# A mixed attention and expert layer on eight cores: smaller first pieces for the own tokens, a held-back load queue, and a new place for the up products

## The chip, the cores and the metric

The kernel runs on the 8 cores of one Trainium2 chip. The metric is the device time of the slowest core in microseconds (us). The cores do not exchange data inside the kernel: each computes the output of its own 1,024 tokens and one further row.

## What is computed

The input x has 8 sequences of 1,024 tokens with 256 features. After a layer norm, three things are added to x: a linear-attention branch (per feature a decayed running sum over the tokens, then an RMS norm and a product with `o_w`), a shared feed-forward network, and a routed one in which each token picks 2 of 8 experts.

```python
xn = _layernorm(x, axis=-1)
S = lam * S + kh[..., None] * v_t; o_t = einsum('hd,bhdv->bhv', qh, S)     # scan over the tokens
attn = (o * rsqrt(mean(o * o) + EPS) * norm_weight) @ o_w.T
scores = softmax(xn @ w_gate.T); topk_idx, weights = two groups, then two experts of 8
h = silu(grouped_mm(routed_in, w1)) * grouped_mm(routed_in, w3)
shared = silu(xn @ sw1.T) * (xn @ sw3.T) @ sw2.T
out = shared.at[topk_idx].add(grouped_mm(h, w2)); return x + attn + out
```

The rows that the experts are given are sorted by expert, so where a token's expert row falls depends on the routing of all 8,192 tokens; each core therefore routes all of them. The reference adds the routed outputs at row numbers that are expert numbers, so they touch only the first eight rows: core c adds them up for one row.

## The kernel before, in words

The order of work is written out by hand, one list per engine; there is no planner. Semaphores tie the lists together, and an engine that meets an unfulfilled wait holds all that is queued behind it.

**Loads.** SyncE (SP) issues the own tokens in four parts of two 128-token tiles, 256 KB each (`own`, L261), with the up weights (`wup`, 512 KB, L260) between the second and third, and then all other tokens in seven pieces of 1 MB (`xt`, L263), already transposed by the host. ScalarE (ACT) issues the small ones: parameters, identity, one row, the constants (`cst`, L339).

**Head.** For each part, VectorE (DVE) takes mean and variance (`layer_norm`, L486 to L492), GpSimd (POOL) the inverse root (L302), ACT and DVE one tile each of the normalizing (`xn`, L383 and L727), and TensorE (PE) transposes (L859). Two parts make one group of 512 tokens: the transposes of both fill two PSUM banks, and only then ACT copies them to `xnt` (L347). With `xnt` PE computes the four up products of the shared network, `up_part(i, m, n)` (L868): group i, half m, n = 0 gate and n = 1 up. DVE runs the decayed sums (`scan`, L501) and their squares (`e_squares`, L536 and L539).

**Routing.** For pieces 1 to 7 of `xt`, PE computes the logits (`route_x`, L880) and, from squares that ACT makes (`squares`, L355), the second moments (`route_squares`, L880). `route_own` (L889) does it for the own tokens and `route_mean_squares` (L896) adds the squares of the sums. These go to one bank, in two batches: batch 0 is own tokens and pieces 1 to 3. ACT copies the bank (`copy_logits`, L367), PE transposes it (L918), DVE makes the softmax arguments (L575 to L604), ACT the exponentials (`router_exp`, L372), and DVE scores, ranks and row places (L611 to L717). Batch 1 follows in the same way.

**Tail.** PE adds up the counts of both batches (L1049), DVE makes from them the row weights (`ws`, L803 to L814), PE transposes these (L1078), gathers (L1094) and reduces (L1109), with what is left of the output products (L925) between, and ends in one row (L1059).

## Time and profile before

| | us |
|---|---|
| median of 3 runs | 78.15 (78.11 to 78.59) |
| the profiled execution | 78.31 |
| its span, core 3 (the slowest) | 76.5 |
| spans of the 8 cores | 75.4 to 76.5 |
| PE busy / DVE busy / ACT busy / POOL busy in that span | 71.2 / 59.2 / 47.6 / 9.7 |

The span runs from the first to the last instruction of one core; 1.8 us of the profiled time lie around it. The granted TensorE clock is at its full level in all of the span. A row of the timeline gives start, duration, engine, line and operation, and in brackets how long the engine had been idle before it and what ended the idle time. In such a row x4 of a product in f32 are two products, since each is recorded twice.

### The profile page before, as it was taken

What the parts mean: (1) busy time and instruction counts of PE and PEld (TensorE: products, weight loads), DVE (VectorE), ACT (ScalarE), POOL (GpSimd) and SP (SyncE); (2) the same over time, 40 slices, a digit from 0 to 9 for tenths busy, and PEclk for the clock granted to TensorE, in tenths of its full rate; (3) what the DMA queues carried; (4) which work ended last, traced back from release to release, by engine and by line L of the source; (5) the groups of instructions that cost most, each with busy time, mean ns of one, the idle gap of its engine ahead of it and who ended that gap; (6) DMA issues with size and microseconds to landing.
All of it is one profiled execution on the core that took longest, in us unless ns stands there. A gap on an engine that the chain in (4) does not pass through costs nothing.

```text
span 76.5 us, 1901 instructions; the slowest of 8 cores (75.4 to 76.5 us)
## 1 busy us (share of the span) xinstructions
PE 71.2 (93%) x744; PEld 46.1 (60%) x744; DVE 59.2 (77%) x197; ACT 47.6 (62%) x69; POOL 9.7 (13%) x30
## 2 busy tenths in 40 slices
PE   3999896999999999999999999999799999999970
PEld 3999742636553453534453887358486777767750
DVE  2076767899999588699999999999989998982210
ACT  0296655399992959949493759835546644769200
POOL 6017227400000003500000200000700000000000
PEclk9999999999999999999999999999999999999999
DMA  1899999999999899830999894000000024032100
GB/s 13 248 195 276 319 305 276 306 353 351 381 304 347 308 317 349 291 116 11 302 246 296 233 385 173 17 0 0 0 9 4 0 102 172 0 137 107 39 9 1
DMA packets 4681, 13.96 MB, mean 182 GB/s; under 512 B 568, under 2 KB 832, under 8 KB 4544
## 3 DMA queue, kind: packets, MB, share of 16 engines
q1 hardware_dynamic: 4216, 13.63, 55.9%
q10 hardware_dynamic: 456, 0.21, 1.3%
q8 instruction: 6, 0.10, 0.6%
q14 instruction: 3, 0.02, 0.1%
HBM read 12.79 MB, written 1.05 MB: 181 GB/s over the span
## 4 chain that ended last, share of the span: by engine, by line
PE 75%; DMA 10%; POOL 3%; ACT 3%; DVE 2%; SPq 2%; issue 1%; POOLq 0%; DVEq 0%
PE pair L925 18%; PE pair L880 17%; PE pair L868 16%; DMA own<-x_own 10%; PE pair L1109 6%; PE pair L1094 4%; PE pair L1078 3%; PE pair L1036 2%; PE pair L1059 2%; PE pair L948 2%; ACT xn L383 1%; PE pair L859 1%; PE pair L889 1%; PE pair L918 1%; SPq L261 1%
## 5 line engine op out<-in xcount | busy, mean ns | idle before, releaser
L868 PE MATMUL pair<-xnt,wup 128*128 128x512 f32 x32 | 15.9, 611 | 0.0
L469 ACT ACTIVATE xt<-pair 128x1024 f32<-128x1024 f32 (+1 forms) x9 | 8.1, 929 | 3.9 <-PE pair L1094 3.9
L948 PE MATMUL pair<-ones 128*128 128x128 f32 x48 | 8.5, 335 | 1.3 <-DVE ones_b L722 1.3
L948 PEld LDWEIGHTS pair<-ones 128*128 128x128 f32 x48 | 7.6, 243 | 1.5 <-DVE ones_b L722 1.3
L355 ACT ACTIVATE sq_b<-xt 128x2048 f32<-128x2048 f32 x4 | 7.6, 1908 | 1.1 <-DMA xt<-x_t 1.0
L925 PE MATMUL pair<-wdn,xn 128*128 128x256 f32 x32 | 8.1, 392 | 0.0
L925 PE MATMUL pair<-wo,e_sb 128*128 128x256 f32 x32 | 8.0, 389 | 0.0
L868 PEld LDWEIGHTS pair<-xnt,wup 128*128 128x128 f32 x32 | 5.3, 190 | 4.6 <-issue 4.3
L880 PE MATMUL pair<-xt,wgx 128*32 128x256 f32 x112 | 7.4, 382 | 0.0
L925 PEld LDWEIGHTS pair<-wdn,xn 128*128 128x128 f32 x32 | 5.7, 189 | 1.7 <-issue 0.8
L925 PEld LDWEIGHTS pair<-wo,e_sb 128*128 128x128 f32 x32 | 5.7, 190 | 1.1 <-ACT xt L423 0.2
L355 ACT ACTIVATE sq<-xt 128x2048 f32<-128x2048 f32 x3 | 5.7, 1909 | 0.8 <-DMA xt<-x_t 0.8
L486 DVE BATCH_NORM_STATS2 stats<-own 128x6 f32<-128x256 f32 x8 | 3.0, 418 | 3.7 <-DMA own<-x_own 3.7
L880 PEld LDWEIGHTS pair<-xt,wgx 128*32 128x32 f32 x112 | 3.3, 109 | 3.4 <-issue 1.5
L1109 PE MATMUL pair<-xt,ws 128*32 128x128 f32 x128 | 4.9, 278 | 0.0
L383 ACT ACTIVATE xn<-own,shift,rstd 128x256 f32<-128x256 f32 x5 | 2.9, 597 | 2.9 <-POOL shift L305 2.9
L880 PE MATMUL pair<-sq_b,wsq 128*32 128x256 f32 x64 | 4.2, 380 | 0.0
L1094 PE MATMUL pair<-a_blk,ws_tr_sb 64*128 64x256 f32 x32 | 3.7, 322 | 0.0
L1109 PEld LDWEIGHTS pair<-xt,ws 128*32 128x32 f32 x128 | 3.1, 109 | 1.1 <-issue 0.3
L859 PE MATMUL pair<-ident,xn 128*128 128x128 f32 x16 | 2.5, 281 | 1.2 <-ACT xn L383 1.2
L317 POOL TENSOR_TENSOR rms<-rms,power 128x8 f32<-128x8 f32 x1 | 1.6, 1633 | 15.7 <-DVE rms L543 15.7
L428 ACT ACTIVATE xt<-pair 128x512 f32<-128x512 f32 x3 | 1.8, 598 | 2.9 <-PE pair L925 2.9
(182 smaller groups left out, 127.6 us busy)
## 6 DMA issues: line engine op xcount, KB each, us to landing
xt<-x_t SPq DMA_DIRECT2D x7, 1024.0 KB, 17.7
xt<-w SPq DMA_DIRECT2D x4, 512.0 KB, 8.2
own<-x_own SPq DMA_DIRECT2D x4, 256.0 KB, 5.8
sq<-w SPq DMA_DIRECT2D x1, 1024.0 KB, 12.7
out_own<-own SPq DMA_DIRECT2D x4, 256.0 KB
wup<-w_up SPq DMA_DIRECT2D x1, 512.0 KB, 7.6
wdn<-w_down SPq DMA_DIRECT2D x1, 256.0 KB, 21.4
wo<-w_o SPq DMA_DIRECT2D x1, 256.0 KB, 18.8
```

The source lines that it names most:

```text
L355: A.activation(sq_of[a][:, :, h * HALF:h * HALF + HALF], xt[:, :, HALF * j:HALF * j + HALF], ACT.Square).then_inc(sq_ready, 1)
L383: A.activation(xn[:, n, :], own[:, n, :], ACT.Identity, bias=shift[:, n:n + 1], scale=rstd[:, n:n + 1]).then_inc(xn_ready[i], 1)
L469: A.activation(s_rows[:, n % ROW_BUFS, part], z[n % 2][:, part], ACT.Silu).then_inc(row_act_ready, 1)
L486: V.bn_stats(stats[:, t, :], own[:, t, :]).then_inc(stat_step, 1)
L859: last = T.transpose(tp[i // 2][k][:, (at + t) * P:(at + t + 1) * P], xn[:, OT * i + t, k * P:(k + 1) * P], ident)
L868: last = T.matmul(up[i][2 * m + n], wup[:, k, cols], xnt[:, i, k, :], start=(k == 0), stop=(k == KC - 1))
L880: last = T.matmul(to[:, halves, :], w[:, SLOT * slot:SLOT * slot + SLOT], groups[:, c, halves, :], start=(start and j == 0), stop=(stop an ...
L925: last = T.matmul(bank_of[:, t * DIM:(t + 1) * DIM], rows_of(t, k), w[:, k, :], start=(k == 0), stop=(k == KC - 1))
L948: T.matmul(bank[6][:, 0:P], ones[:, :], ones[:, :], start=True, stop=True)
L1078: last = T.transpose(p_wst[:, j * P:(j + 1) * P], ws[:, t:t + 4, :].rearrange("p t r -> p (t r)"), ident)
L1094: last = T.matmul(z[n % 2][:, u * TILE + j * DIM:u * TILE + (j + 1) * DIM], ws_t[q][rows_u, at * P:(at + 1) * P], a_blk[rows_u, :, :].rear ...
L1109: last = T.matmul(p_acc[SLOT * c:SLOT * c + SLOT, :], ws[:, 8 * n + j, :], s_rows[:, n % ROW_BUFS, at * HID:(at + 1) * HID], start=(n == 0 ...
```

## The change

- The transposes of each part of two tiles go to a bank of their own (`tp[i]`), and `copy_x(i)` copies both halves of the features of one part in one instruction of 512 columns. `xnt_ready` counts parts.
- The first product of the up weights is made in two halves of 256 tokens, one behind each of the first two copies. The second product (`up_part(0, 0, 1)`) stands whole ahead of the transposes of part 2; before, half of it stood there, and the small product `p_qk` was ahead of it.
- SP waits for the first own part (`own_in[0]`) before it issues own part 2 and all that is behind it. The load of the constants moves from ACT's list to SP's, behind own part 3.
- DVE copies the gate mean before the statistics of the row, not between parts 2 and 3, and runs `scan(0)` before the small parameter work.
- At the end of batch 0, PE does half of `up_part(0, 1, 1)` before `route_x(3)`, and `route_squares(3)` behind `route_mean_squares`. ACT copies the logits before the silu `silu(0, 1)`.
- Three of the products on ones with which PE passes the time in the head are left out (two of the first 14, one of the three behind the transposes of part 1).

```diff
--- before.py
+++ after.py
@@ -22,7 +22,7 @@
...
 LN_EPS, RMS_EPS = 1e-5, 1e-6
-CLOCK_PRODUCTS = 14
+CLOCK_PRODUCTS = 12
 ACT_PAIRS = 3
...
@@ -43,7 +43,7 @@
...
 OWN_TILES = NT * TT
-QK_SETUP, TOP_SETUP, C_SETUP = 1, 4, 7
+TOP_SETUP = 4
 
...
@@ -191,12 +191,12 @@
...
         bank = [pairs[i // 2][:, (i % 2) * 512:(i % 2 + 1) * 512] for i in range(8)]
-        tp = [[bank[0], bank[1]], [bank[2], bank[3]]]
+        tp = [bank[i].rearrange("p (k n) -> p k n", k=KC) for i in range(OWN_PARTS)]
 
...
         l_bank = bank[7]
-        p_qk, p_wg, p_row = bank[6][:, 0:KC], bank[5][:, 0:EO], bank[2][:, 0:KC * E]
+        p_qk, p_wg, p_row = bank[0][:, 0:KC], bank[5][:, 0:EO], bank[2][:, 0:KC * E]
         lt = [bank[0], bank[1]]
...
@@ -258,7 +258,9 @@
...
                     sp.dma_start(wup[:, :, :], w_up.rearrange("p (k n) -> p k n", k=KC)).then_inc(up_in, 16)
+                    sp.wait_ge(own_in[0], 16)
                 sp.dma_start(own[:, OT * i:OT * i + OT, :], x_ov[i]).then_inc(own_in[i], 16)
+            sp.dma_start(cst[:, :], consts).then_inc(cst_in, 16)
             for i, (at, n) in enumerate(PIECES):
...
@@ -336,15 +338,14 @@
...
             act.dma_start(row[:, :], x_row).then_inc(row_in, 16)
-            act.dma_start(cst[:, :], consts).then_inc(cst_in, 16)
             act.wait_ge(zeros_set, 8)
...
             def copy_x(i):
-                for k in range(KC):
-                    act.wait_ge(tp_ready, 2 * i + k + 1)
-                    A.activation(xnt[:, i, k, :], tp[i][k], ACT.Copy).then_inc(xnt_ready, 1)
+                at = OT * P * (i % 2)
+                act.wait_ge(tp_ready, i + 1)
+                A.activation(xnt[:, i // 2, :, at:at + OT * P], tp[i], ACT.Copy).then_inc(xnt_ready, 1)
 
...
@@ -386,18 +387,20 @@
...
             copy_x(0)
+            copy_x(1)
             act.wait_ge(row_step, 6)
...
             normalize(3, [0])
-            copy_x(1)
+            copy_x(2)
+            copy_x(3)
             squares(1)
...
             squares(3)
+            copy_logits(0)
             silu(0, 1)
-            copy_logits(0)
             squares(4)
...
@@ -496,7 +499,7 @@
...
                 for k in range(KC):
-                    dve.wait_ge(xnt_ready, 2 * i + k + 1)
+                    dve.wait_ge(xnt_ready, 2 * i + 2)
                     start = e_sb[:, k, TILE * i - 1:TILE * i] if i else 0.0
...
@@ -736,6 +739,8 @@
...
             done(V.reciprocal(lam[:, :], lam[:, :]))
+            dve.wait_ge(gate_mean, 1)
+            done(V.tensor_copy(top[:, 0:EO], p_wg))
             dve.wait_ge(row_in, 16)
...
@@ -744,21 +749,19 @@
...
             layer_norm(2)
+            layer_norm(3)
             dve.wait_ge(zeros_set, 4)
-            dve.wait_ge(gate_mean, 1)
-            done(V.tensor_copy(top[:, 0:EO], p_wg))
-            layer_norm(3)
             for k in range(KC):
...
             normalize(3, [1])
+            scan(0)
             dve.wait_ge(qk_sum, 1)
...
             V.tensor_tensor(o_scale[:, :], c_col[:, :], par[:, S_NW:S_NW + KC], ALU.mult).then_inc(params, 1)
-            scan(0)
             scan(1)
...
@@ -852,22 +855,19 @@
...
             def transposes(i):
-                at = OT * (i % 2)
                 pe.wait_ge(xn_ready[i], OT)
...
                     for t in range(OT):
-                        last = T.transpose(tp[i // 2][k][:, (at + t) * P:(at + t + 1) * P],
-                                           xn[:, OT * i + t, k * P:(k + 1) * P], ident)
-                    if at:
-                        last.then_inc(tp_ready, 1)
-
-            def up_part(i, m, n, parts=range(KC)):
+                        last = T.transpose(tp[i][:, k, t * P:(t + 1) * P], xn[:, OT * i + t, k * P:(k + 1) * P], ident)
+                last.then_inc(tp_ready, 1)
+
+            def up_part(i, m, n, parts=range(KC), tokens=slice(0, TILE)):
 
...
                 for k in parts:
-                    last = T.matmul(up[i][2 * m + n], wup[:, k, cols], xnt[:, i, k, :], start=(k == 0),
+                    last = T.matmul(up[i][2 * m + n][:, tokens], wup[:, k, cols], xnt[:, i, k, tokens], start=(k == 0),
                                     stop=(k == KC - 1))
-                if k == KC - 1:
+                if k == KC - 1 and tokens.stop == TILE:
                     last.then_inc(up_ready, 1)
...
@@ -894,7 +894,7 @@
...
                     last = T.matmul(l_bank[SLOT * c:SLOT * c + SLOT, 0:SUB], wsq[:, STAT_AT:STAT_AT + SLOT],
-                                    e_sq[:, 0, SUB * c:SUB * c + SUB], start=False, stop=True)
+                                    e_sq[:, 0, SUB * c:SUB * c + SUB], start=False, stop=False)
                 last.then_inc(ms_routed, 1)
...
@@ -958,21 +958,18 @@
...
             transposes(1)
-            keep_clock(3)
+            keep_clock(2)
             pe.wait_ge(up_in, 16)
             pe.wait_ge(xnt_ready, 1)
-            up_part(0, 0, 0, [0])
+            up_part(0, 0, 0, tokens=slice(0, TILE // 2))
             pe.wait_ge(xnt_ready, 2)
-            up_part(0, 0, 0, [1])
+            up_part(0, 0, 0, tokens=slice(TILE // 2, TILE))
+            pe.wait_ge(setup, TOP_SETUP)
+            up_part(0, 0, 1)
+            transposes(2)
             pe.wait_ge(cst_in, 16)
-            pe.wait_ge(setup, QK_SETUP)
             T.matmul(p_qk, heads, qk[:, :], start=True, stop=True).then_inc(qk_sum, 1)
-            pe.wait_ge(setup, TOP_SETUP)
-            up_part(0, 0, 1, [0])
-            transposes(2)
-            up_part(0, 0, 1, [1])
             transposes(3)
-            pe.wait_ge(setup, C_SETUP)
             up_part(0, 1, 0)
...
@@ -984,12 +981,12 @@
...
             route_squares(2)
+            up_part(0, 1, 1, [0])
             route_x(3)
-            route_squares(3)
             route_mean_squares()
-            up_part(0, 1, 1, [0])
+            route_squares(3, stop=True)
+            up_part(0, 1, 1, [1])
             route_transposes(0)
-            up_part(0, 1, 1, [1])
             route_x(4, start=True)
...```

SP's list of loads, `own` and `xt` tokens, `wup` the up weights, `cst` the constants. Before:

```order
L261 DMA own<-x_own 128x512 x2
L260 DMA wup<-w_up 128x1024
L261 DMA own<-x_own 128x512 x2
L263 DMA xt<-x_t 128x2x1024 x7
L264 DMA wdn<-w_down 128x512
L265 DMA wo<-w_o 128x512
```

and now:

```order
L262 DMA own<-x_own 128x512 x2
L260 DMA wup<-w_up 128x1024
L262 DMA own<-x_own 128x512 [waits own_in0]
L262 DMA own<-x_own 128x512
L263 DMA cst<-consts 128x221
L265 DMA xt<-x_t 128x2x1024 x7
L266 DMA wdn<-w_down 128x512
L267 DMA wo<-w_o 128x512
```

The two first parts and the up weights are issued as before; ten loads stand behind the new wait.

ACT's list from the squares of piece 1 to the exponentials of batch 0 (`l_sb` is the copy of the logits, `xn<-pair` a silu, `sq` and `sq_b` the squares). Before:

```order
L355 ACTIVATE sq<-xt 128x2x1024 [waits xt_in0]
L355 ACTIVATE sq_b<-xt 128x2x1024 [waits xt_in1]
L360 ACTIVATE xn<-pair 128x512 [waits up_ready]
L355 ACTIVATE sq_b<-xt 128x2x1024 [waits xt_in2]
L360 ACTIVATE xn<-pair 128x512 [waits up_ready]
L367 ACTIVATE l_sb<-pair 128x512 [waits ms_routed,sq_routed,x_routed]
L355 ACTIVATE sq<-xt 128x2x1024 [waits xt_in3,sq_routed]
L355 ACTIVATE sq<-xt 128x2x1024 [waits xt_in4,sq_routed]
L372 ACT_TABLE_LOAD
L372 ACTIVATE prob<-prob 128x288 [waits scaled]
```

and now:

```order
L356 ACTIVATE sq<-xt 128x2x1024 [waits xt_in0]
L356 ACTIVATE sq_b<-xt 128x2x1024 [waits xt_in1]
L361 ACTIVATE xn<-pair 128x512 [waits up_ready]
L356 ACTIVATE sq_b<-xt 128x2x1024 [waits xt_in2]
L368 ACTIVATE l_sb<-pair 128x512 [waits ms_routed,sq_routed,x_routed]
L361 ACTIVATE xn<-pair 128x512 [waits up_ready]
L356 ACTIVATE sq<-xt 128x2x1024 [waits xt_in3,sq_routed]
L356 ACTIVATE sq<-xt 128x2x1024 [waits xt_in4,sq_routed]
L373 ACT_TABLE_LOAD
L373 ACTIVATE prob<-prob 128x288 [waits scaled]
```

The second silu and the copy of the logits have changed places; the exponentials stand behind the squares of piece 5 in both.

PE's list at the end of batch 0 (`wgx` the logits' products, `wsq` those of the squares, `xt,wsq` at L896 the mean squares, `l_sb` the transposes of the logits). Before:

```order
L880 MATMUL pair<-xt,wgx 32x256 x8
L880 MATMUL pair<-sq_b,wsq 32x256 x8
L880 MATMUL pair<-xt,wgx 32x256 x8
L880 MATMUL pair<-sq_b,wsq 32x256 x8
L896 MATMUL pair<-xt,wsq 32x256 x4
L868 MATMUL pair<-xnt,wup 128x512
L918 MATMUL pair<-ident,l_sb 128x128 x4
L868 MATMUL pair<-xnt,wup 128x512
```

and now:

```order
L880 MATMUL pair<-xt,wgx 32x256 x8
L880 MATMUL pair<-sq_b,wsq 32x256 x8
L868 MATMUL pair<-xnt,wup 128x512
L880 MATMUL pair<-xt,wgx 32x256 x8
L896 MATMUL pair<-xt,wsq 32x256 x4
L880 MATMUL pair<-sq_b,wsq 32x256 x8
L868 MATMUL pair<-xnt,wup 128x512
L918 MATMUL pair<-ident,l_sb 128x128 x4
```

The products of the squares of piece 3 have moved behind the mean squares, and one half of the up product ahead of piece 3.

## Rows read from the trace of the kernel before

**Rows 1.** Cores: span and mean granted clock.

```profile
core 3: 76.5 us, clock 1.000
core 5: 76.3 us, clock 1.000
```

**Rows 2.** Chain of waits, core 3: start us, us, what.

```profile
2.10 7.91 DMA own<-x_own
...
58.01 0.65 PE pair L1078 x4
```

**Rows 3.** Timeline of PE, core 3, head to tail.

```profile
13.57 0.66 PE L859 MATMUL pair<-ident,xn 128*128 128x128 f32 x4 [0.82 <-ACT xn L383]
...
17.17 1.07 PE L889 MATMUL pair<-xnt,wgx 128*32 128x256 f32 x16
...
22.73 1.05 PE L880 MATMUL pair<-sq_b,wsq 128*32 128x256 f32 x16
23.59 0.63 PE L896 MATMUL pair<-xt,wsq 128*32 128x256 f32 x8
```

**Rows 4.** Timeline of DVE, core 3, from the scores of batch 0 to the row weights.

```profile
31.25 0.42 DVE L611 TENSOR_REDUCE total<-prob 128x32 f32<-128x256 f32 x1 [0.79 <-ACT prob L372]
...
57.66 0.28 DVE L814 TENSOR_TENSOR ws<-hot,row_wl 128x128 f32<-128x128 f32 x1
```

**Rows 5.** Windows, core 3: stretch, length, busy by engine (count), clock, DMA share, GB/s.

```profile
31.25:57.94 26.69, 26.30 (x226) 16.27 (x218) 25.14 (x94) 17.12 (x34) 2.37 (x6) 1.00 0.46 142
...
1.50:4.12 2.62, 2.62 (x13) 2.62 (x14) 0.00 (x0) 0.75 (x1) 0.36 (x4) 1.00 1.04 228
4.12:5.36 1.24, 1.24 (x9) 1.24 (x9) 1.15 (x6) 1.21 (x3) 0.00 (x0) 1.00 0.77 148
...
17.50:27.50 10.00, 10.00 (x150) 5.20 (x146) 8.90 (x21) 7.80 (x7) 0.00 (x0) 1.00 0.97 329
```

**Rows 6.** Timeline of ACT, core 3, from the second silu to the exponentials.

```profile
22.34 0.58 ACT L360 ACTIVATE xn<-pair 128x512 f32<-128x512 f32 x1
24.38 0.60 ACT L367 ACTIVATE l_sb<-pair 128x512 f32<-128x512 f32 x1 [1.46 <-PE pair L896]
24.87 1.90 ACT L355 ACTIVATE sq<-xt 128x2048 f32<-128x2048 f32 x1
27.55 1.91 ACT L355 ACTIVATE sq<-xt 128x2048 f32<-128x2048 f32 x1 [0.78 <-DMA xt<-x_t]
...
30.78 0.44 ACT L372 ACTIVATE prob<-prob 128x288 f32<-128x288 f32 x1
```

**Rows 7.** DMA issues, core 3: size of each, us from issue to landing.

```profile
own<-x_own SPq DMA_DIRECT2D x1, 256.0 KB, 3.4
...
xt<-x_t SPq DMA_DIRECT2D x1, 1024.0 KB, 20.7
```

**Rows 8.** Timeline of DVE, core 3, own part 0 to the transposed logits.

```profile
4.14 0.75 DVE L486 BATCH_NORM_STATS2 stats<-own 128x6 f32<-128x256 f32 x2 [2.88 <-DMA own<-x_own]
...
9.10 0.13 DVE L745 TENSOR_SCALAR row_neg<-row_mv 8x1 f32<-8x1 f32 x1
10.04 0.75 DVE L486 BATCH_NORM_STATS2 stats<-own 128x6 f32<-128x256 f32 x2 [0.81 <-DMA own<-x_own]
...
11.25 0.16 DVE L749 COPY top<-pair 128x9 f32<-128x9 f32 x1
...
22.31 1.23 DVE L539 TENSOR_TENSOR xt<-xt 128x1024 f32<-128x1024 f32 x1
...
25.76 0.19 DVE L575 COPY newton_t<-pair 128x32 f32<-128x32 f32 x1 [0.76 <-PE pair L918]
```

**Rows 9.** Timelines of DVE and ACT, core 5.

```profile
6.61 0.75 DVE L486 BATCH_NORM_STATS2 stats<-own 128x6 f32<-128x256 f32 x2 [1.34 <-DMA own<-x_own]
...
10.40 0.73 DVE L486 BATCH_NORM_STATS2 stats<-own 128x6 f32<-128x256 f32 x2
...
24.73 0.60 ACT L367 ACTIVATE l_sb<-pair 128x512 f32<-128x512 f32 x1 [1.59 <-PE pair L896]
```

## The prediction

> **What bounds the kernel now.** I read the cores first: core 3 is the slowest, at the full clock, and core 5 is 0.2 behind it [rows 1], so I argue on core 3 and check core 5. The chain of waits names TensorE nearly all the way from own part 2, issued at 2.10 and landed at 10.0, to the end [rows 2]. That reads as if whatever TensorE gains in the head comes out at the end. PE's own row agrees as far as it goes: it sat idle for 0.82 before the transposes of part 2 [rows 3].
>
> The other engines say otherwise. DVE waited 0.79 for the exponentials of batch 0, began its scores at 31.25 and ended the first row weights at 57.94 (57.66 + 0.28) [rows 4]. In these 26.69 it is busy for 25.14, in 94 instructions, the rest being the short gaps between dependent ones [rows 5]. PE's transposes of these weights start at 58.01 [rows 2], 0.07 later. So here two chains tie, and a PE that comes earlier would only wait for DVE. ACT's rows say what starts DVE's chain: the exponentials (30.78 to 31.22) stand behind the squares of piece 5, which began at 27.55 after 0.78 of waiting for that piece's load [rows 6]. **The bound is therefore: landing of piece 5, squares, table load and exponentials (31.25 - 27.55 = 3.70), DVE (26.69), and from there to the end of the span 76.5 - 57.94 = 18.56.** The end is the start of the squares of piece 5 plus 48.95. The window 31.25:57.94 is untouched by the change, and so is all behind it.
>
> **The change, part by part.** So only what moves the start of the squares of piece 5 counts. It is the later of two times.
>
> (a) *The landing of piece 5*, 27.5 on core 3. Before it stand all own parts, the up weights, the constants and four pieces; the same bytes stand before it now. From 17.5 to 27.5 the load engines are full (DMA share 0.97, 329 GB/s) [rows 5]. What can change is the filling at the start. The new wait ends when part 0 has landed, 4.1 (DVE begins it at 4.14) [rows 8], so part 2 is issued at about 4.15 in place of 2.10: 2.05 later. In front of it stand parts 0 and 1 and the up weights, 1.05 MB, besides the small loads. From 1.50 to 4.12 at 228 GB/s, 0.60 MB moved, and to 5.36 another 0.18 [rows 5]: 0.78 MB, and part of that belonged to loads that are now held back. At 5.36 some 0.27 MB or more would thus still be ahead, about 1 us of work at the rates seen. Bounds: later by 2.05 if the engines have nothing else; earlier by what the thin stretch 4.12:5.36 loses against the full rate, (329 - 148) x 1.24 = 0.22 MB or 0.68 us, if the crowd of queued loads was its cause. I take 0, since the work ahead covers the hold-back.
>
> (b) *ACT's list before it.* Call S the start of DVE's statistics of part 2 (10.04) [rows 8]. The copy of the logits began at 24.38 [rows 6], S + 14.34; on core 5 it is 24.73 - 10.40 = 14.33 [rows 9]. So this stretch is rigid and is DVE's: the squares of the sums end at 23.54 (22.31 + 1.23) [rows 8] and PE's mean squares start at 23.59 [rows 3]. Now DVE has one step less behind S (the gate mean's copy: 11.25 to the next at 11.45, 0.2), and PE has the squares of piece 3 behind the mean squares, 23.59 - 22.73 = 0.86 [rows 3]. The copy of the logits begins at S + 14.34 - 0.2 + 0.86 = S + 15.0. Then ACT has 0.49 to the next start, now the silu (0.58) and the squares of piece 4 (1.90) [rows 6]: the squares of piece 5 can begin at S + 17.97. Before, the silu was done in an idle stretch (it began at 22.34, and 1.46 of idle time followed) [rows 6]; now it stands on the path. With S = 10.04 this is 28.0, 0.46 later than before: **this reordering loses unless S comes forward by 0.5**, to 9.58.
>
> How far does S come? Two things set it. One is DVE's own list: from 4.14 to 9.23 (9.10 + 0.13) it was busy with parts 0 and 1 and the row [rows 8], and the gate mean's copy (0.2) is added there, so S is not before 9.43 unless part 0 lands earlier. The other is the landing of part 2. Part 0 took 3.4 from its issue [rows 7], part 2 7.91 [rows 2]; from 4.15 these give 7.6 and 12.1. Nearest is the view by bytes: what stands in front of part 2 is the same as before less the constants, and fewer bytes behind compete with it while it waits, so a little before 10.0. I take 9.5: squares of piece 5 at 27.5 by both (a) and (b).
>
> (c) *PE's head.* One more product of 512 columns ahead of the transposes of part 2 fills the 0.82 of idle time, and the copies by parts let the first product start sooner. PE reaches the own routing (17.17 before [rows 3]) some 0.8 earlier, counted from S, and waits about 0.6 for the mean squares: worth nothing behind 57.94. The fewer products on ones cost nothing: PE there waits for loads. The split product has the same columns, each copy is 512 columns as before. The wait for the constants ahead of the transposes of part 3 is hidden if they land before about 13.5; issued at about 5 they have 8.5 us. SP has only loads behind its new wait; nobody but those who wait for the loads sees it.
>
> The sum: 27.55 + 48.95 = 76.5, no change. The profiled execution took 78.31 for that span and stands 0.16 above the median, so I forecast **78.2**.
>
> A rule of the Trainium skill speaks against the change. The rows show that part 2 was issued early and landed 7.91 later with the engines busy all that time [rows 2, 5], so being early bought it a place in a queue. The Trainium skill, "DMA: Bandwidth & Descriptors", section "Rules for kernel authors", says to issue a DMA early and wait late, as the fixed setup cost then overlaps. By that rule the later loads would be late by the hold-back, the upper bound of (a), and rival 3 is what it would do here.
>
> **Rivals.**
>
> 1. *The first loads gain room* (0.22). Parts 0 and 1 and then all pieces come earlier, and the thin stretch fills. For it: on core 5 DVE sat idle 1.34 for part 1 until 6.61 [rows 9], while that part had been issued next to part 0. Then piece 5 comes up to 0.68 earlier and S up to 0.7 or more: 77.4 to 77.9. Against it: the rate is also thin when less is queued.
> 2. *A late part on the new ACT path* (0.16). If on one core part 1 stays as late as on core 5, then S = 10.40 + 0.2 = 10.6, the squares of piece 5 begin at 28.6 and the span is 77.5: 79.2. It decides from S = 9.6; milder cases give 78.4 to 78.9. At its worst (part 2 at 12.1) it is 80.7.
> 3. *The load engines run dry* (0.12). The held-back loads leave a hole between the up weights and part 2. The end moves with piece 5, one for one: 78.5 to 80.3. It decides as soon as the hole exceeds a few tenths.
> 4. *The hold-back does nothing to the order of landings* (0.10): part 2 still lands at 10.0, S = 10.04, and the order of (b) costs 0.46: 78.6.
>
> The forecast case has 0.40.
>
> **How the numbers follow.** A measurement of this kernel tells about 1% (0.78) from no change. Faster by more needs piece 5 before 26.8 and S before 8.8 on every core: 0.13, all from rival 1. Slower by more: 0.09 from rival 3, 0.07 from rival 2, 0.02 from rival 4: 0.18. The rest, 0.69, is within. The range is 77.4 to 79.2: the lower end is the best of rival 1, the upper the core 5 case of rival 2 and the first half of rival 3.
>
> **What would show it.** In the profile after: the squares of piece 5 still wait for their load, or begin right behind those of piece 4; DVE's scores start 3.7 after that and the row weights end 26.7 later; the copy of the logits begins 15.0 behind S; PE now waits a microsecond or so for the picks or the weights of batch 1 and not in the head; part 2 lands between 9 and 10. Wrong would be: a piece 5 at another time (a), a DVE that begins part 2 before 9 or after 10 (b), or a window from scores to row weights that is no longer 26.7.

## The result: 1% slower, and the profile after

The change measured 79.17 us (median of six runs, 78.99 to 80.61) against 78.29 for the kernel before in the same session: a ratio of 1.0107, 95% interval 1.0075 to 1.0139. Two later measurements gave 1.0073 [1.0035, 1.0112] and 1.0085 [1.0056, 1.0114]. So the change costs 0.6 to 0.9 us. The time lies within the forecast range, 0.03 below its upper end; the forecast of no change does not hold, and the cause below is not the one that was given the largest chance. The ratios are formed without executions more than 1.5% above the fastest of their kernel, and this also leaves out some at the full clock with one late core, so the experiments give all executions at the full clock beside them.

The profile shown is that of the second measurement (the profiled execution took 79.44 us for a span of 77.6), since the first profile has one core with a load of `xt` that came very late; it is used below for that. From the page, then three of the eight cores:

```profile
span 77.6 us, 1895 instructions; the slowest of 8 cores (76.3 to 77.6 us)
PE 70.4 (91%) x742; PEld 46.2 (60%) x742; DVE 59.0 (76%) x197; ACT 47.5 (61%) x69; POOL 9.6 (12%) x30
```

```profile
core 1: 76.3 us, clock 1.000
core 3: 77.6 us, clock 1.000
core 4: 76.8 us, clock 1.000
```

Cores 0, 2, 5, 6 and 7 have 76.4, 76.4, 76.4, 76.7 and 76.6; the time is made by core 3 alone. [rows 1] have the same picture with a smaller distance. What is late on core 3 stands at the head of its chain of waits (start us, us, what):

```profile
1.17 5.88 DMA own<-x_own
7.07 0.76 DVE stats L489 x2
...
59.32 0.46 PE pair L1075 x4
```

In [rows 2] the chain began with own part 2. Now it begins with own part 1, the second load of all, issued at 1.17 and landed at 7.05. The timeline of DVE on this core (start, us, engine, line, operation, out<-in, shape, count, idle time before and its releaser):

```profile
4.22 0.75 DVE L489 BATCH_NORM_STATS2 stats<-own 128x6 f32<-128x256 f32 x2 [2.95 <-DMA own<-x_own]
...
7.07 0.75 DVE L489 BATCH_NORM_STATS2 stats<-own 128x6 f32<-128x256 f32 x2 [1.54 <-DMA own<-x_own]
...
11.01 0.13 DVE L750 TENSOR_SCALAR row_neg<-row_mv 8x1 f32<-8x1 f32 x1
11.07 0.73 DVE L489 BATCH_NORM_STATS2 stats<-own 128x6 f32<-128x256 f32 x2
...
22.98 1.23 DVE L542 TENSOR_TENSOR xt<-xt 128x1024 f32<-128x1024 f32 x1
...
32.42 0.42 DVE L614 TENSOR_REDUCE total<-prob 128x32 f32<-128x256 f32 x1 [0.34 <-ACT prob L373]
...
58.78 0.28 DVE L817 TENSOR_TENSOR ws<-hot,row_wl 128x128 f32<-128x128 f32 x1
```

Part 1 keeps DVE waiting for 1.54, its list from there to part 2 takes 4.00, and part 2 begins at S = 11.07 with no wait of its own. So S is set by the landing of part 1. From the scores to the end of the first row weights it is 59.06 - 32.42 = 26.64, against 26.69 in [rows 4] and [rows 5]:

```profile
17.50:27.50 10.00, 10.00 (x136) 4.99 (x139) 8.00 (x17) 6.64 (x7) 0.00 (x0) 1.00 1.02 329
32.42:59.06 26.64, 26.18 (x234) 16.64 (x222) 25.09 (x94) 17.22 (x34) 2.71 (x6) 1.00 0.47 141
```

(The windows: stretch, length, busy us and count of PE, weight load, DVE, ACT and POOL, clock, DMA share, GB/s.) DVE runs the same 94 instructions in it, and the load engines move the same 329 GB/s before it. The difference is in ACT's row between S and the scores, to be read against [rows 6]:

```profile
25.95 0.60 ACT L368 ACTIVATE l_sb<-pair 128x512 f32<-128x512 f32 x1 [3.11 <-PE pair L880]
26.45 0.59 ACT L361 ACTIVATE xn<-pair 128x512 f32<-128x512 f32 x1
26.93 3.71 ACT L356 ACTIVATE sq<-xt 128x2048 f32<-128x2048 f32 x2
30.66 1.28 ACT L373 ACT_TABLE_LOAD   x1
31.95 0.44 ACT L373 ACTIVATE prob<-prob 128x288 f32<-128x288 f32 x1
```

The copy of the logits waits 3.11 for PE, idle time into which nothing may move. The silu stands behind it, and the squares of pieces 4 and 5 run as one block of 3.71, with no wait for a load between them. It looks so on all eight cores in all three profiles of the change. The load of piece 5, for which [rows 6] show ACT waiting, holds nothing up any more. PE's row says who the copy waits for:

```profile
24.36 0.61 PE L896 MATMUL pair<-xt,wsq 128*32 128x256 f32 x8
24.79 1.05 PE L880 MATMUL pair<-sq_b,wsq 128*32 128x256 f32 x16
...
28.89 1.07 PE L880 MATMUL pair<-sq,wsq 128*32 128x256 f32 x16 [0.56 <-ACT sq L356]
...
56.74 0.43 PE L1056 MATMUL pair<-wdn,row_ht 128*32 128x64 f32 x16 [0.46 <-POOL row_en L332]
...
59.16 0.62 PE L1075 MATMUL pair<-ident,ws 128*128 128x128 f32 x4
```

The mean squares (L896) start 0.15 after DVE's squares of the sums (24.21), then come the squares of piece 3, and the copy starts behind those. PE's transposes of the row weights (L1075) start 0.10 after the weights.

Between S and the end this chain has no slack on such a core, so its span is a sum: S + 14.88 (copy) + 0.98 (squares of pieces 4 and 5 begin) + 5.49 (scores) + 26.64 + 0.10 + 18.44 = **S + 66.5**. It gives 77.6 for core 3 and, with S = 9.80 and 10.26, 76.3 and 76.8 for cores 1 and 4. On cores 0 and 2, with S near 9.0, ACT's squares of piece 3 begin only at 21.5, when that piece has landed, and both cores end at 76.4: an early S is stopped by a load there. I call an end that a load sets, and that an earlier S can't better, a floor. The kernel before has another constant and another such floor, and the experiments measure both.

### The profile page after: what moved, and what is told of

Same layout as the page of the kernel before. It is cut to its first block, busy times and chain, and to the rows that moved or that the text cites. A ratio compares the mean times of both kernels' runs of the same rounds, so it can differ in the third digit from the quotient of the medians.

```text
span 78.7 us, 1895 instructions; the slowest of 8 cores (75.5 to 78.7 us)
## 1 busy us (share of the span) xinstructions
PE 71.2 (90%) x742; PEld 46.6 (59%) x742; DVE 58.9 (75%) x197; ACT 47.8 (61%) x69; POOL 9.6 (12%) x30
## 3 DMA queue, kind: packets, MB, share of 16 engines
HBM read 12.79 MB, written 1.05 MB: 176 GB/s over the span
## 4 chain that ended last, share of the span: by engine, by line
PE 57%; DMA 26%; ACT 7%; SPq 3%; issue 2%; POOL 2%; POOLq 0%; DVE 0%; ACTq 0%; DVEq 0%
DMA xt<-x_t 21%; PE pair L925 17%; PE pair L880 10%; PE pair L868 9%; PE pair L1106 6%; DMA own<-x_own 5%; PE pair L1091 4%; PE pair L1075 2%; ACT sq_b L356 2%; PE pair L1033 2%; ACT sq L356 2%; PE pair L1056 2%; SPq L265 2%; PE pair L948 2%; SPq L262 1%
## 5 line engine op out<-in xcount | busy, mean ns | idle before, releaser
L868 PE MATMUL pair<-xnt,wup 128*128 128x512 f32 (+1 forms) x36 | 15.6, 560 | 0.0
L356 ACT ACTIVATE sq_b<-xt 128x2048 f32<-128x2048 f32 x4 | 7.6, 1910 | 4.4 <-DMA xt<-x_t 4.4
L868 PEld LDWEIGHTS pair<-xnt,wup 128*128 128x128 f32 x36 | 6.2, 190 | 5.1 <-issue 4.9
L880 PE MATMUL pair<-xt,wgx 128*32 128x256 f32 x112 | 7.4, 382 | 1.3 <-DMA xt<-x_t 1.3
L880 PEld LDWEIGHTS pair<-xt,wgx 128*32 128x32 f32 x112 | 3.2, 109 | 4.8 <-DMA xt<-x_t 2.1
L489 DVE BATCH_NORM_STATS2 stats<-own 128x6 f32<-128x256 f32 x8 | 3.0, 413 | 3.7 <-DMA own<-x_own 3.7
L356 ACT ACTIVATE sq<-xt 128x2048 f32<-128x2048 f32 x3 | 5.6, 1910 | 0.0
L880 PE MATMUL pair<-sq_b,wsq 128*32 128x256 f32 x64 | 4.2, 382 | 0.4 <-ACT sq_b L356 0.4
L880 PE MATMUL pair<-sq,wsq 128*32 128x256 f32 x48 | 3.2, 381 | 0.6 <-ACT sq L356 0.6
L304 POOL TENSOR_TENSOR rstd<-var_eps,power 128x2 f32<-128x2 f32 x4 | 2.9, 721 | 5.4 <-DVE neg_mean L495 5.4
## 6 DMA issues: line engine op xcount, KB each, us to landing
xt<-x_t SPq DMA_DIRECT2D x7, 1024.0 KB, 18.1
own<-x_own SPq DMA_DIRECT2D x4, 256.0 KB, 4.3
sq<-w SPq DMA_DIRECT2D x1, 1024.0 KB, 11.0
out_own<-own SPq DMA_DIRECT2D x4, 256.0 KB
wdn<-w_down SPq DMA_DIRECT2D x1, 256.0 KB, 21.7
wo<-w_o SPq DMA_DIRECT2D x1, 256.0 KB, 18.4
```

The costliest lines, as they stand in the source:

```text
L304: G.tensor_tensor(rstd[:, at], var_eps[:, at], power[:, :].to_broadcast([P, OT]), ALU.pow)\
L356: A.activation(sq_of[a][:, :, h * HALF:h * HALF + HALF], xt[:, :, HALF * j:HALF * j + HALF], ACT.Square).then_inc(sq_ready, 1)
L489: V.bn_stats(stats[:, t, :], own[:, t, :]).then_inc(stat_step, 1)
L868: last = T.matmul(up[i][2 * m + n][:, tokens], wup[:, k, cols], xnt[:, i, k, tokens], start=(k == 0), stop=(k == KC - 1))
L880: last = T.matmul(to[:, halves, :], w[:, SLOT * slot:SLOT * slot + SLOT], groups[:, c, halves, :], start=(start and j == 0), stop=(stop an ...
```

## The experiments

Two theories. **Order**: the new order of batch 0 on PE and ACT lengthens the chain from S; before, where ACT waited for the load of piece 5 in any case, a somewhat later S cost nothing, and this shelter is gone. **Hold-back**: the loads issued later disturb the landings. Every kernel is set against the kernel before in its own session. The columns in us and the number of executions are those in which all cores had the full clock; "slowest" is the mean over them of the slowest core's span, and brackets give the same for the kernel before. The mean core, the standard deviation (sd) and the last column go over every core at the full clock, also where another core of the same execution was not.

| session | kernel | ratio, 95% | executions | median (before) | slowest (before) | mean core (before) | sd of cores (before) | cores over 78.0 |
|---|---|---|---|---|---|---|---|---|
| 1 | the change | 1.0073, 1.0035 to 1.0112 | 9 | 79.44 (78.78) | 77.64 (76.97) | 76.70 (76.44) | 0.59 (0.35) | 4 of 93 |
| 1 | change without the wait | 1.0070, 1.0023 to 1.0117 | 6 | 79.07 | 77.30 | 76.68 | 0.44 | 0 of 93 |
| 1 | change, old order | 1.0121, 1.0065 to 1.0177 | 1 | 79.53 | 77.70 | 76.58 | 0.62 | 1 of 39 |
| 1 | order alone | 1.0126, 1.0076 to 1.0177 | 6 | 79.77 | 77.98 | 77.29 | 0.50 | 2 of 48 |
| 2 | before, once more | 0.9997, 0.9960 to 1.0034 | 8 | 78.75 (78.93) | 77.01 (77.07) | 76.43 (76.36) | 0.39 (0.42) | 0 of 77 |
| 2 | wait alone | 1.0017, 0.9976 to 1.0058 | 10 | 79.34 | 77.63 | 76.59 | 0.57 | 4 of 94 |
| 3 | the change | 1.0085, 1.0056 to 1.0114 | 10 | 79.02 (78.32) | 77.18 (76.54) | 76.38 (75.93) | 0.57 (0.40) | 0 of 80 |
| 3 | head, old products on ones | 1.0018, 0.9983 to 1.0053 | 11 | 78.68 | 76.70 | 75.86 | 0.49 | 0 of 88 |
| 3 | before, exponentials earlier | 0.9991, 0.9963 to 1.0019 | 12 | 78.18 | 76.46 | 75.80 | 0.40 | 0 of 96 |
| 3 | that head, exponentials earlier | 0.9998, 0.9966 to 1.0030 | 12 | 78.29 | 76.47 | 75.73 | 0.46 | 0 of 96 |

Of the kernel before, none of 632 cores in the three sessions was over 78.0.

**The change once more, and the kernel before once more.** No edit in either.

> The change once more, for a profile without the disturbance of the first and for its time beside the others. All theories: 79.1 to 79.2, some 0.9 above the kernel before; the copy of the logits begins 14.9 behind S (DVE's start on own part 2) on every core, the squares of piece 5 begin right behind those of piece 4, and the scores 26.7 before the row weights.

> The kernel before once more, for a profile of it on the same chip as its neighbours. All theories: the same time as the kernel before; on each core the copy of the logits at S + 14.3; piece 5 lands at 26 to 28, and the squares of piece 5 begin at the later of that and 2.2 to 2.4 behind the copy of the logits.

The kernel before against itself agrees within 0.4%, so the loss is real. In session 1 the mean core of the change loses 0.26 and the slowest core 0.67, so more than half of the loss is a wider spread; in session 3 it is 0.45 of 0.64, and less than a third is spread.

The repeat of the kernel before holds a core with nearly the S of core 3 above. Its rows (core 2; DVE, then ACT, then PE):

```profile
10.99 0.73 DVE L486 BATCH_NORM_STATS2 stats<-own 128x6 f32<-128x256 f32 x2
...
31.32 0.41 DVE L611 TENSOR_REDUCE total<-prob 128x32 f32<-128x256 f32 x1
...
57.84 0.28 DVE L814 TENSOR_TENSOR ws<-hot,row_wl 128x128 f32<-128x128 f32 x1
```

```profile
25.31 0.60 ACT L367 ACTIVATE l_sb<-pair 128x512 f32<-128x512 f32 x1 [1.58 <-PE pair L896]
25.81 3.70 ACT L355 ACTIVATE sq<-xt 128x2048 f32<-128x2048 f32 x2
```

```profile
58.46 0.60 PE L1078 MATMUL pair<-ident,ws 128*128 128x128 f32 x4
```

Here S is 10.99, the copy comes 14.32 behind it, and the span is 76.9 = S + 65.9. Against core 3 of the change: S +0.08, the stretch to the copy +0.56, ACT's stretch to its squares +0.48 (0.98 against 0.50), from there to the scores -0.02, from the scores to the end of the row weights -0.16 (26.64 against 26.80), and -0.24 at the transposes, where PE was 0.34 behind the weights and is now 0.10 behind: together +0.7, which is 77.6 - 76.9. The floor of the kernel before is the landing of piece 5: [rows 6] give 27.55 + 48.95 = 76.5. It holds up to S = 76.5 - 65.9 = 10.6. In no profile of the change is this floor touched (the lower one that piece 3 sets is), and S + 66.5 passes 76.5 from S = 10.0. Where piece 5 lands as late as in [rows 6], an S between these two was free before and is paid one for one now, and a later one costs 0.6 more than it did. This floor differs from core to core: over the 16 cores of the two profiles of the kernel before, piece 5 landed between 26.1 and 27.5, and core 5 of [rows 9], with S = 10.40, ended at 76.3 = S + 65.9 without waiting for it. At the mean landings of 26.7 and 27.0 the floor is 75.6 to 76.0, which S + 66.5 passes from S = 9.1 to 9.5. So the mean core pays too.

**The order alone** (before, with the new order of batch 0):

```diff
-            silu(0, 1)
             copy_logits(0)
+            silu(0, 1)
...
+            up_part(0, 1, 1, [0])
             route_x(3)
-            route_squares(3)
             route_mean_squares()
-            up_part(0, 1, 1, [0])
-            route_transposes(0)
+            route_squares(3, stop=True)
             up_part(0, 1, 1, [1])
+            route_transposes(0)
```

> The kernel before with only the new order at the end of batch 0 on PE and ACT. Theory A: the copy of the logits at S + 15.2 and the squares of piece 5 at S + 18.1 instead of at the landing of their load; with S of 10.0 to 10.4 on the slow cores that is 28.1 to 28.5, 0.5 to 1.0 later: 78.8 to 79.3. Theory B: 78.3, as the kernel before.

The mean core loses 0.85 and the slowest 1.01. The order alone is dearer than the change. Core 3, ACT and PE:

```profile
26.23 0.60 ACT L367 ACTIVATE l_sb<-pair 128x512 f32<-128x512 f32 x1 [3.21 <-PE pair L880]
...
27.20 3.71 ACT L355 ACTIVATE sq<-xt 128x2048 f32<-128x2048 f32 x2
```

```profile
23.74 1.07 PE L880 MATMUL pair<-xt,wgx 128*32 128x256 f32 x16
24.62 0.61 PE L896 MATMUL pair<-xt,wsq 128*32 128x256 f32 x8
25.06 1.05 PE L880 MATMUL pair<-sq_b,wsq 128*32 128x256 f32 x16
```

S is 10.76 there, the copy S + 15.47. DVE's squares of the sums end at 24.24, the mean squares start 0.38 later: PE's row has no gap between 22.68 and there, and one half of the up product (22.68 to 23.74) now stands in it. In the change PE is earlier by its new head, the mean squares are 0.15 behind DVE, and DVE itself needs 13.14 from S in place of 13.48: S + 14.88. So the head and the shorter list of DVE give back 0.6 of what the order costs, and the change is the remainder.

**The order taken back out of the change** (on ACT and on PE, the reverse of the diff above):

> The change, but with the order of the kernel before at the end of batch 0: the squares of piece 3 ahead of the mean squares and both halves of the up product behind on PE, the second silu ahead of the copy of the logits on ACT. Theory A (the new order lies on the path: 0.86 on PE and 0.58 on ACT behind DVE's rigid stretch): the copy of the logits begins at S + 14.0, the squares of piece 5 at S + 16.4 or when their load lands, whichever is later, so 0.8 to 1.2 less than the change: 78.0 to 78.4. Theory B (the loss comes from the held-back or moved loads and the parts): no gain from this, 79.0 to 79.2.

This missed: no gain came. The chain itself did get shorter as expected: on core 2, with S = 10.87, the copy begins 13.97 behind S, 0.9 earlier than in the change, and the squares of piece 4 follow 0.50 behind it. But two things stand in its runs. Nine of its 48 cores had a mean granted clock of 0.975 to 0.978, with a mean span of 77.84, so that in only one execution all cores had the full clock. And in its profile, the old order pays for late loads (ACT, core 2; then core 5):

```profile
24.84 0.60 ACT L368 ACTIVATE l_sb<-pair 128x512 f32<-128x512 f32 x1 [1.64 <-PE pair L896]
...
28.83 1.91 ACT L356 ACTIVATE sq<-xt 128x2048 f32<-128x2048 f32 x1 [1.59 <-DMA xt<-x_t]
```

```profile
21.97 1.91 ACT L356 ACTIVATE sq_b<-xt 128x2048 f32<-128x2048 f32 x1 [1.56 <-DMA xt<-x_t]
...
25.59 0.60 ACT L368 ACTIVATE l_sb<-pair 128x512 f32<-128x512 f32 x1 [1.22 <-PE pair L896]
```

On core 2 piece 5 came 1.3 later than in [rows 6]; on core 5 piece 3 came 1.4 later than on core 3 of the kernel before, and the copy stands behind PE's products of its squares. There ACT began these squares at 20.53:

```profile
20.53 1.91 ACT L355 ACTIVATE sq_b<-xt 128x2048 f32<-128x2048 f32 x1
```

That late loads and clocks are the whole reason is argued, not shown; in the time, the order theory is shown by its addition to the kernel before and not by its removal from the change.

**The change without the wait on the queue of loads:**

```diff
-                    sp.wait_ge(own_in[0], 16)
```

> The change without SP's wait for own part 0; the constants stay on SP's list behind own part 3. Theory A: the hold-back changes neither S nor the path much, 79.0 to 79.3. Theory B: the wait is the loss, 78.2 to 78.5, with piece 5 landing earlier than in the change by up to 2.

The ratio is that of the change, and the mean core too (76.68 and 76.70). But the slowest core is 0.33 over the kernel before where the change is 0.67 over it, and no core is over 78.0. With six executions the difference is no more than a hint; the next kernel supports it.

**The wait alone** (before, with the wait and the constants issued behind the own parts; twelve loads stand behind the wait in the order list above, not ten):

```diff
+                    sp.wait_ge(own_in[0], 16)
...
+            sp.dma_start(cst[:, :], consts).then_inc(cst_in, 16)
...
-            act.dma_start(cst[:, :], consts).then_inc(cst_in, 16)
```

> The kernel before with only the loads of the change: SP waits for own part 0 before it issues part 2 and the rest, and the constants are on SP's list behind part 3. Theory A: landings of part 2 and piece 5 within 0.3 of those before, the time that of the kernel before within 0.3. Theory B (the hold-back makes a hole): piece 5 up to 2 later, 0.5 to 2 above the kernel before.

The ratio of 1.0017 says that it costs nothing, but it leaves out four executions at full clock in each of which one core stood at 78.1 to 78.5. With them the slowest core is 0.56 over the kernel before and the median 0.41. One of the four is the profiled one (core 7, ACT), where core 3 of the kernel before has the same squares at 20.53:

```profile
22.90 1.91 ACT L356 ACTIVATE sq_b<-xt 128x2048 f32<-128x2048 f32 x1 [2.20 <-DMA xt<-x_t]
```

This core had S = 8.99 and ended at 78.1, with piece 3 landed at 22.88. The first profile of the change has one such core (core 5: 78.7 at full clock, S only 10.15, piece 3 at 23.84):

```profile
23.86 1.91 ACT L356 ACTIVATE sq_b<-xt 128x2048 f32<-128x2048 f32 x1 [2.95 <-DMA xt<-x_t]
```

In four of the six profiles with the wait one core's piece 3 landed at 21.9 to 23.8; in the eight others the latest is 21.65. In session 2 cores over 78.0 were 4 of 94 in this kernel and none of 255 in the kernel before and its repeat. So the wait leaves the landings alone in the mean and, as far as these small counts show, makes one core's piece 3 late now and then. How it does so, three loads later, no row shows, and in session 3 the change had no such core in ten executions and still lost 0.64 on its slowest core.

**The head alone**, and **the silu put back ahead of the copy** in the change. The first is the change with the loads and the order of before; the second is one line:

```diff
-            copy_logits(0)
             silu(0, 1)
+            copy_logits(0)
```

> Only the head of the change: parts of two tiles, the split product, the DVE order and the fewer products on ones. Loads and the order at the end of batch 0 as before. Theory A (the order is the cost, the head is harmless): copy of the logits at S + 14.1, the squares of piece 5 mostly wait for their load, the time that of the kernel before within 0.3. Theory D (own part 1 arrives late and the longer DVE list ahead of S passes this on): S is 0.2 later on cores where part 1 lands after 5.5, and the copy at S + 14.1 gives this back: no net effect. Theory E (the head costs, by PE idling in it or by a lowered clock): 0.5 or more above the kernel before, with cores at a clock of 0.98.

> The change, but ACT makes the second silu ahead of the copy of the logits, as before; PE's order stays the new one. Theory A (ACT's new order puts the silu on the path): copy of the logits at S + 14.9 as in the change, squares of piece 5 at 2.3 behind it in place of 2.8, or at the landing of the piece; core spans 0.3 to 0.5 shorter on average than the change's, 0.3 to 0.5 below it in time. Theory C (the loads' landings decide): no difference from the change, since the squares then wait for piece 5.

Neither tells its price by its time. In 7 of 8 executions of the first and 6 of 7 of the second, several cores ran at a mean clock of 0.84 and ended 10 us later. The windows of core 4 of the first, in the form shown above:

```profile
12.00:13.00 1.00, 1.00 (x5) 0.49 (x4) 0.90 (x7) 0.32 (x1) 0.68 (x3) 1.00 0.96 295
13.00:14.00 1.00, 1.00 (x4) 0.35 (x3) 0.42 (x2) 0.88 (x3) 0.92 (x3) 0.98 1.00 336
14.00:15.00 1.00, 1.00 (x10) 1.00 (x9) 1.00 (x2) 0.88 (x2) 0.32 (x1) 0.81 1.09 328
84.00:85.00 1.00, 0.00 (x0) 0.00 (x0) 0.22 (x1) 0.00 (x0) 0.00 (x0) 0.81 0.08 16
```

The granted clock falls to 0.81 at 14 and stays to the end. On the cores that were spared the mean spans were 76.50 and 76.45. In the same session the kernel before had it in 2 of 23 executions, its repeat in 1 of 10 and the wait alone in none of 12; the two kernels here carry the change's fewer products on ones.

One core of the second that kept the full clock still shows what the silu costs (core 2, S = 11.27, ACT):

```profile
26.16 0.60 ACT L368 ACTIVATE l_sb<-pair 128x512 f32<-128x512 f32 x1 [2.99 <-PE pair L880]
26.65 3.70 ACT L356 ACTIVATE sq<-xt 128x2048 f32<-128x2048 f32 x2
```

The copy stands at S + 14.89, as in the change, but the squares follow 0.49 behind it in place of 0.98, and the span is 77.4 = S + 66.1. So about 0.4 of the 0.6 lies in the silu.

Another fall of the clock is shorter. Two profiled cores with a mean of 0.978 had the lower of the two levels (0.50, which is 1.2 of 2.4 GHz) for some 3 us in the head. Core 1 of the first kernel, whose own part 1 landed at 7.08, before and in it:

```profile
8.00:9.00 1.00, 0.13 (x1) 0.16 (x2) 0.76 (x6) 0.00 (x0) 0.51 (x1) 1.00 0.86 277
12.00:13.00 1.00, 1.00 (x4) 0.82 (x4) 0.97 (x6) 0.60 (x1) 0.53 (x2) 0.50 0.92 311
```

PE was busy for only 0.13 of the microsecond from 8 to 9; the clock is at 0.50 from 10.5 to 13 and back at 1.00 at 14. In sessions 1 and 2 a mean of 0.975 to 0.978 stands at 32 of 368 cores of the kernels with the change's fewer products, and at 5 of 592 of those with the old number. The spans of the 32 were 76.9 to 79.3. These cores are no part of the 0.6 to 0.9 that the change costs, which is there at the full clock, but they look like a second cost of it; no pair of kernels that differ in these products alone was run in one session. In session 3 neither kind had any.

**The head with its old number of products on ones** (the head alone, and):

```diff
-CLOCK_PRODUCTS = 12
+CLOCK_PRODUCTS = 14
...
-            keep_clock(2)
+            keep_clock(3)
```

> Only the head of the change, as in head_only, but with the three products on ones put back (14 ahead of the gate mean, 3 behind the transposes of part 1). In head_only the granted clock fell to 0.81 at 14 us on some pairs of cores in 7 of 8 executions. Theory G (PE's idle gaps in the head, wider by the missing products, bring that on): few or no such executions here, as with the kernel before. Theory H (it comes from the other edits of the head, or from the chip at that time): as many as in head_only. In undisturbed executions 78.7 to 79.0, the kernel before within 0.3.

> The change once more, for the fall of the clock to 0.81. Theory G and H alike: it is there in most executions if it belongs to the head of the change and this chip; if it stays away, as in the first two measurements of the change, it belongs to the chip on which head_only ran or to the mix of head and order. Undisturbed executions 0.7 to 0.9 above the kernel before.

The head has no low clock in any of 88 cores, its mean core is 75.86 against 75.93 and its slowest 0.16 later: an earlier PE head buys nothing, as (c) had it. The change beside it lost 0.64 on the slowest core and has no low clock either, with the fewer products. So whether these products prevent the long fall to 0.81 is open: it went with the session as much as with the kernel.

**The exponentials earlier.** If the chain squares, exponentials, scores is the bound, then exponentials ahead of the squares of piece 5 should move the end. Done to the kernel before, and to the head just shown:

```diff
             squares(4)
-            squares(5)
             router_exp(0)
+            squares(5)
...
-            route_squares(5)
-            route_x(6)
             pe.wait_ge(h_ready, 1)
             up_part(1, 0, 1)
+            route_squares(5)
+            route_x(6)
```

> The kernel before, but ACT makes the exponentials of batch 0 ahead of the squares of piece 5, and PE does the up product up_part(1, 0, 1) ahead of the products of these squares. If the chain from the landing of piece 5 over ACT to DVE's scores is the bound, as the prediction says, the scores begin at 6.0 behind the copy of the logits (30.3 in place of 31.2 on the slowest core), the row weights 26.7 later, and PE, which has 0.4 to reserve there, ends 0.3 to 0.6 earlier: 78.2 to 78.5 where the kernel before takes 78.8. If PE alone is the bound: no change.

> Head of the change with its fillers, loads and the order at the end of batch 0 as before, and the exponentials ahead of the squares of piece 5. The copy of the logits at S + 14.1, the scores 6.0 behind it, and PE comes 0.8 earlier by the head, so that the gain is not cut off by PE: 0.5 to 1.0 below the kernel before (77.8 to 78.3) in undisturbed executions. If late own parts decide (S of 10.5 and more on some core), 0.2 to 0.5.

Neither is told from the kernel before. The mean core gains 0.13 and 0.20. Core 7 of the second, ACT, POOL and PE:

```profile
24.09 0.60 ACT L367 ACTIVATE l_sb<-pair 128x512 f32<-128x512 f32 x1 [1.90 <-PE pair L895]
...
29.54 0.44 ACT L372 ACTIVATE prob<-prob 128x288 f32<-128x288 f32 x1 [1.75 <-DVE prob L606]
```

```profile
54.37 0.29 POOL L330 TENSOR_TENSOR row_en<-row_e,row_rms 128x64 f32<-128x64 f32 x1
```

```profile
54.81 0.43 PE L1055 MATMUL pair<-wdn,row_ht 128*32 128x64 f32 x16 [0.33 <-POOL row_en L330]
...
57.22 0.60 PE L1074 MATMUL pair<-ident,ws 128*128 128x128 f32 x4
```

The scores start at 30.1, 1.15 before [rows 4], and the row weights are ready 0.35 before PE takes them: PE has waited for POOL's `row_en` and carries that to its transposes. So a second bound lies within 0.4 of the first, and the DVE chain can't be shortened by more than that alone. Nor did the chain from S get shorter by it. The exponentials now wait 1.75 for DVE's softmax arguments, and the scores start 6.0 behind the copy, as on core 5 of the kernel before (24.73 to 30.73): what is gone is only the wait for piece 5. No version beats the kernel before by what can be measured.

## Why the prediction was right or wrong, step by step

- **The bound** (start of the squares of piece 5 + 48.95). Right: 48.9 on core 3 of the change (28.73 to 77.6; the block of two squares ends at 30.64 and one takes 1.91), 26.64 of it in DVE's window. It holds for later starts only; exponentials moved earlier met PE's own bound within 0.4.
- **(a) Landing of piece 5, taken as unchanged.** Right in the mean: over eight cores 26.67 and 27.02 in the two profiles of before and 27.03, 27.04 and 26.55 in those of the change. Part 2, issued at 4.21 in place of 2.10, landed at 10.15 on core 3. The DMA row of parts 2 and 3 (size, median us to landing) is shorter by as much as the issue was later, against 7.91 in [rows 2]:

```profile
own<-x_own SPq DMA_DIRECT2D x2, 256.0 KB, 5.9
```

  The prediction read the rule of the Trainium skill ("DMA: Bandwidth & Descriptors", "Rules for kernel authors": issue early, wait late, as the fixed setup cost overlaps) as making such a part about 2 late. In this trace the part, issued 2.1 later, landed 0.14 later, with the load engines busy meanwhile (DMA share 0.87 from 4.12 to 7.05). Neither rival 1 (room for the first loads) nor rival 3 (a hole) came about, and what rival 4 said of the landings did. Not foreseen by any case: a late piece 3 on one core now and then, in the runs with the wait (with the wait alone, slowest core +0.56).
- **(b) The order.** S + 15.0 for the copy was right (14.88). S + 17.97 for the squares of piece 5 is 0.3 too late (17.66), as the sum adds the whole durations of the silu and the squares (0.58 and 1.90) where the next one starts 0.48 and 1.80 behind. In the working, DVE saves 0.36 and not 0.2.
- **(b) The value of S: the step that failed.** I took 9.5 for a kernel whose time is that of the slowest of eight cores. In the three profiles of the change S is 9.80, 9.91 and 9.60 in the mean and 10.88, 11.07 and 10.20 at its largest; in the two of the kernel before the mean is 9.82 and 10.07, so S came forward hardly at all. An S later than 10 is what the prediction itself had named as the sign of being wrong in (b). I named DVE's list from part 0 and the landing of part 2 as the two things that set S. On the slow core it is the landing of part 1 plus DVE's 4.00 from there. This was in [rows 9], where core 5 waited for that part until 6.61; on core 3, which I argued on, DVE began it at 5.36 without a wait. In every profile two to five of the eight cores begin part 1 past 6, with the wait and without it, and which ones differs. Rival 2 had this mechanism and the price of 79.2, and I gave it 0.16, as if a late part 1 were an accident of a core and not the usual state of the slowest one. That its 79.2 meets the measured 79.17 so closely is partly luck: it had S = 10.6 with the 17.97, the slow core has 11.07 with 17.66, and the two errors nearly cancel.
- **(c) PE's head worth nothing.** Right for the tail: PE waits 0.46 for `row_en` in the change, and the head alone measures 1.0018. On the path from S it was not: there it returned part of the 0.6 by which the order alone is dearer than the change. "The fewer products on ones cost nothing" held for the median, but 32 of 368 cores of the kernels with fewer products had a mean clock of 0.975 to 0.978, against 5 of 592.
- **What I hadn't forecast**: the squares of piece 4 on PE now wait 0.56 for ACT, harmless here; and the spread of the spans. The sheltering load was in the sum as "the later of two times", but I moved both terms to 27.5 and so did not see that the tie leaves no shelter.

## What to carry to other kernels

Where a time is the later of a load and a chain, write the end of every core as a function of the chain's start and of the load, and put into it the latest start seen on any core, not the one of the core under study: here S + 65.9 with a floor of at most 76.5 became S + 66.5 with a lower floor, and the time was set by the cores where one early load came late. A step that stood in an idle stretch is free there and costs its full time once a wait is ordered ahead of it. When the slowest of several cores is the metric, compare the spread of the spans as well as their mean, and count the executions in which a single core is late.

## What the runs showed of the hardware

- Of two loads of 256 KB issued next to each other at the start, the second landed 0.3 to 3.3 later than the first from core to core over 14 profiles (at 4.44 to 7.05 in one execution), with the wait behind them and without it.
- A load of 256 KB issued 2.1 later, while the load engines were busy, landed 0.14 later on core 3; over eight cores own part 2 landed at 9.63 and 9.92 in the mean in the kernel before, and at 9.20, 9.68 and 8.87 in the change.
- In 13 of 15 executions of two kernels in one session two or more cores had a mean granted clock of 0.84. In the two that were profiled it fell to 0.81 at 13 to 15 us and stayed there, and cost 10 us of span (86.4 against 76.2 on other cores). It fell on neighbours with even and odd number together (0 and 1, 2 and 3, and so on). What brings it on was not settled.
- A clock of 0.50 for some 3 us in the head shows as a mean of 0.978. Means of 0.975 to 0.978 stood at 32 of 368 cores of the kernels with fewer products on ones and at 5 of 592 of the others, in two of three sessions. On the core shown PE had been busy for 0.13 of the microsecond from 8 to 9, before the clock fell.
